# Two layers of gated cross attention and MLP on one core: loads and weight splits at the start, the seam between the layers, and two orders of TensorE's work inside attention stations

## The chip, the cores and the metric

The kernel runs on one core of a Trainium2 chip. Its engines each run their own list of instructions and meet at semaphores: TensorE (PE, matmul and transposes), VectorE (DVE), ScalarE (ACT), GpSimd (POOL), and SyncE (SP), which here only issues DMAs. The metric is the device time of one execution in microseconds (us).

## The reference, cut to what matters

Eight sequences of 512 tokens with 512 features go through two layers. Each layer adds a gated cross attention over 120 context rows, then a gated MLP.

```
x = x + tanh(g_xattn[0]) * L0_xattn(layernorm(x), ctx, ctx, Wq, bq, Wk, bk, Wv, bv, Wo, bo)
x = x + tanh(g_ffn[0])   * L0_ffn(layernorm(x), w1, b1, w2, b2)
x = x + tanh(g_xattn[1]) * L1_xattn(layernorm(x), ctx, seg_id, ...)
x = x + tanh(g_ffn[1])   * L1_ffn(layernorm(x), fast_b, w_fc, w_proj, u, v, gate)

# L0_xattn: 16 heads of 32; only the 12 largest of 120 scores of a query are kept
rel = einsum('bhqd,bhkd->bhqk', q, k) / sqrt(32)
attn = softmax(where(rel < 12th largest of its row, -inf, rel))
out = einsum('bhqk,bhkd->bhqd', attn, v) @ Wo.T + bo
# L0_ffn: one expert for each sequence, 512 -> 2048 -> 512, gelu between
# L1_xattn: q through a rank of 192, k and v through a rank of 128, 64 plain and 64 rotated
#           features a head; a query sees keys seg-2 .. seg alone
scores = (einsum('bqhd,bkhd->bhqk', q_nope, k_nope) + einsum('bqhr,bkr->bhqk', q_rope, k_rope)) / sqrt(128)
# L1_ffn: weights ternarised by row (scale = mean |w|), and a side path of rank 16
h = x @ (tern(w_fc) * scale).T + gate * (x @ v.T @ fast_b.T @ u.T)
y = relu(h)**2 @ (tern(w_proj) * scale).T
```

## The kernel before

**Products.** A matmul of fp32 values is made of three matmuls of fp16 halves, high by high, low by high, high by low: `product`, L701 to L703 in layer 0, L1482 to L1484 in layer 1. A tile therefore has two halves, such as `wkh` and `wkl`; ACT writes the high one, DVE subtracts it and writes the low one.

**Turns and stations.** Each layer is a function, and in it each engine has its list written out by hand as `turn(b, c, nxt)`: a loop over stations `k` that runs the attention of sequence b beside the MLP of sequence c = b−1, and the context (keys and values) of the sequence after. Layer 0 has 43 stations in a turn and 9 turns: the first has no MLP, the last (`b is None`) no attention. Attention works on four tiles of 128 queries by four groups of four heads, 16 steps in all; r = k−15 numbers the later part of a step. `MLP_AT` says which MLP products stand at which station; at some (r = 0, 5, 9, 13, 16, 17 among them) there is none. Stations in the text are those of r.

**A step of layer 0's attention.** PE makes the scores of a step into bank `bS`; ACT copies them (`sc`, L563); DVE finds the 12th largest (L1015, L1018); POOL cuts what lies under it and writes `ex` (L466, L470), one of two buffers, for which it waits until the transposes of two steps ago are done (`cut`); ACT takes the exponentials (L575); PE transposes them into bank `bP` (L780); ACT copies `bP` to `pt` (L584); PE makes the value product from `pt` (L790). At a station PE runs, in this order, the scores of one step, the transposes of `ex` of step r−2 and the value product of step r−3. The transposes wait for the exponentials of r−2 and, since `bP` is a single bank, for `pt` of r−3; the value product waits for `pt` of r−3.

**A step of layer 1's attention.** Here a step needs the query, transposed: PE makes the query `project`, DVE and ACT rotate it, PE transposes it (`q_transpose`, L1631) into `bT`, ACT copies the high half (`l_qkth`, L1420) and DVE the low one (`l_qktl`, L1846). Scores go through DVE's mask and row maximum (L1904, L1907), ACT's negative maximum `l_nb` and exponentials (L1452), PE's transposes of them (L1679), ACT's `l_pt` (L1461) and PE's value product (L1693). At a step s PE runs project(s+6), scores(s), the transposes of exponentials (s−2), q_transpose(s+2), the value product (s−3).

**The start.** SP loads Wk, Wv, Wq and Wo (1 MB each) through two staging areas `wstage`, the third and fourth after the low half of the first and second. POOL issues six small loads (gates, biases), clears tiles and makes `ident`. ACT and DVE scale the constants and split all four weights; PE waits for the identity, four marks of `s_bias` and all four low halves before its first instruction. Then come the three parts of the first context on PE, ACT and DVE (`cxt`, keys, values), and after them station 0.

**The seam.** In layer 0's last turn, beside the last MLP, layer 1's weights are made. SP loads `split` pieces (nine, halves by ACT and DVE) and eight pieces of `w_fc` and `w_proj`, which DVE turns into ternary values (L1087, L1094), PE transposes (`turn_tern`, L851) and ACT copies; `TERN_AT` sets where. The MLP's output has four tiles, in two banks `bM`; tiles 2 and 3 wait until DVE has added tiles 0 and 1 to the residual (`output`, L1048). At the end `fast_side` on PE, DVE and ACT makes `lru`, the side path's scaled `u`, and `gsc`, an output scale. After the last output, `mid` is stored, all engines meet at a barrier, and layer 1 loads its first `cx` and `xin`.

## Time and profile before

| | |
|---|---|
| three runs | 2958.62, 2947.45, 2959.68 us; median 2958.62 |
| the profiled execution | 2955.9 us; its span 2954.1, granted TensorE clock 0.958 of full speed |
| PE | 2602.2 us busy, 88% of the span |
| DVE | 1790.0 us, 61% |
| ACT | 1505.7 us, 51% |
| POOL | 770.4 us, 26% |

The page has the busy time of each engine, the span in 40 slices, the chain of work that ended last, and the groups of instructions. The stages of this kernel have different limits, so the shares of the whole say little; what is needed is the same table for one stretch (windows), and single instructions in order of time with what they waited for (timeline). PE is busy for nine tenths of most slices and for three, seven and eight tenths of the first ones. DMA moves 46 GB/s on the mean.

### The profile page before, as it was taken

Reading aid. Unit: us, or ns where it says so; the run is one execution under the profiler, and the core shown is the slowest. Engines: PE = TensorE matmul, PEld = TensorE weight load, DVE = VectorE, ACT = ScalarE, POOL = GpSimd, SP = SyncE. Lnnn points to the kernel's source line nnn. Section 1 sums busy time; section 2 is a strip of 40 time slices with the busy share of each in tenths; the row PEclk is TensorE's granted clock in tenths of the full one; section 3 lists DMA queues with packets and bytes.
Section 4 is the critical chain, followed back from the end, with each engine's and each line's share of the span. In section 5 each row is a group of like instructions: output and inputs, shape, how many; then the busy total and the mean of one; then the engine's idle time right before and its main releaser. Section 6 shows DMA issues by size and latency. Waiting matters only on the chain.

```text
span 2954.1 us, 45276 instructions
## 1 busy us (share of the span) xinstructions
PE 2602.2 (88%) x15456; PEld 1474.8 (50%) x15456; DVE 1790.0 (61%) x4650; ACT 1505.7 (51%) x4154; POOL 770.4 (26%) x975
## 2 busy tenths in 40 slices
PE   3789999999999999988588989989899898998988
PEld 2545555454646454543364554645546455464453
DVE  3768586767677686847564554645546455464552
ACT  2656474647465564646363443624436344362453
POOL 1807163443527090720110201102011020110200
PEclk8699999999999999999799999999999999999999
DMA  2031312213040403136000000000000000000000
GB/s 85 1 114 34 105 57 85 77 57 104 19 132 12 143 19 115 44 122 213 33 1 18 15 18 11 6 18 15 19 1 16 18 15 19 1 15 18 15 1 15
DMA packets 66901, 134.85 MB, mean 46 GB/s; under 512 B 8074, under 2 KB 9098, under 8 KB 64625
## 3 DMA queue, kind: packets, MB, share of 16 engines
q1 hardware_dynamic: 62032, 123.23, 13.2%
q10 hardware_dynamic: 4224, 8.39, 0.8%
q8 instruction: 125, 2.05, 0.3%
q14 instruction: 104, 0.84, 0.1%
q0 software_dynamic: 416, 0.34, 0.1%
HBM read 106.77 MB, written 16.78 MB: 42 GB/s over the span
## 4 chain that ended last, share of the span: by engine, by line
PE 33%; ACT 8%; DVE 6%; issue 3%; POOL 2%; DMA 0%; POOLq 0%; DVEq 0%; ACTq 0%
ACT l_ex L1452 4%; PE l_bP L1679 2%; PE l_bW L1482 2%; PE l_bT L1631 2%; PE l_bW L1578 2%; PE l_bW L1484 2%; PE l_bW L1483 2%; PE l_bW L1577 2%; PE l_bS L1577 2%; PE l_bS L1578 2%; POOL l_xo L1338 1%; ACT l_pt L1461 1%; PE l_bT L1482 1%; PE l_bT L1502 1%; PE l_bT L1484 1%
## 5 line engine op out<-in xcount | busy, mean ns | idle before, releaser
L466 POOL TENSOR_SCALAR ex<-sc,top 128x120 f32<-128x120 f32 x512 | 360.5, 720 | 352.8 <-DVE top L1018 324.7
L575 ACT ACTIVATE ex<-ex,nb 128x120 f32<-128x120 f32 x512 | 195.7, 383 | 79.7 <-POOL ex L470 77.8
L701 PE MATMUL bM<-w2xh,hxh 128*128 128x512 f16 x512 | 198.9, 388 | 3.7 <-DVE xb L1048 3.7
L1312 POOL TENSOR_TENSOR l_rstd<-l_vare,half 128x1 f32<-128x1 f32 x64 | 41.0, 641 | 610.8 <-DVE l_vare L1749 610.8
L702 PE MATMUL bM<-w2xl,hxh 128*128 128x512 f16 x512 | 198.2, 387 | 0.0
L1452 ACT ACTIVATE l_ex<-l_sc,l_nb 128x120 f32<-128x120 f32 x512 | 195.8, 383 | 4.1
L703 PE MATMUL bM<-w2xh,hxl 128*128 128x512 f16 x512 | 197.3, 385 | 0.0
L470 POOL TENSOR_TENSOR ex<-ex,sc 128x480 f32<-128x480 f32 x128 | 158.1, 1235 | 10.7
L1420 ACT ACTIVATE l_qkth<-l_bT 128x512 f16<-128x512 f32 x128 | 76.5, 598 | 144.8 <-PE l_bT L1631 144.8
L780 PE MATMUL bP<-ident,ex 128*120 128x128 f32 x512 | 86.4, 296 | 58.3 <-ACT pt L584 29.4
L563 ACT ACTIVATE sc<-bS 128x480 f32<-128x480 f32 x128 | 72.8, 569 | 122.9 <-PE bS L703 122.6
L458 POOL TENSOR_TENSOR rstd<-vare,half 128x1 f32<-128x1 f32 x64 | 41.5, 648 | 351.5 <-DVE vare L933 351.5
L1015 DVE MATCH_REPLACE8 rep<-top,sc 128x120 f32<-128x120 f32 x512 | 131.2, 268 | 0.0
L1482 PE MATMUL l_bW<-l_owh,l_aoth 128*128 128x512 f16 x256 | 99.0, 387 | 31.1 <-DVE l_xr L1921 31.1
L1043 DVE TENSOR_TENSOR hxl<-hp,hxh 128x512 f16<-128x512 f32 x128 | 93.9, 734 | 52.8 <-ACT hxh L539 52.8
L1401 ACT ACTIVATE l_rl<-l_bW,l_fsc 128x512 f32<-128x512 f32 x64 | 44.0, 687 | 157.8 <-PE l_bW L1563 157.8
L1829 DVE CAST l_hx1h<-l_rl 128x512 f16<-128x512 f32 x64 | 27.3, 427 | 158.9 <-ACT l_rl L1403 158.9
L1904 DVE TENSOR_TENSOR l_sc<-l_bS,l_pen 128x480 f32<-128x480 f32 x128 | 83.5, 652 | 64.6 <-PE l_bS L1484 64.3
L1401 ACT ACTIVATE l_rl<-l_bS,l_fsc 128x512 f32<-128x512 f32 x64 | 44.0, 687 | 146.7 <-PE l_bS L1563 146.7
L1829 DVE CAST l_hx0h<-l_rl 128x512 f16<-128x512 f32 x64 | 34.5, 538 | 138.8 <-ACT l_rl L1403 138.8
L1846 DVE TENSOR_TENSOR l_qktl<-l_bT,l_qkth 128x512 f16<-128x512 f32 x128 | 88.1, 688 | 48.1 <-ACT l_qkth L1420 46.2
L1018 DVE MAX8 top<-rep 128x8 f32<-128x120 f32 x512 | 107.8, 273 | 14.0 <-DVE rep L1015 0.9
(429 smaller groups left out, 7910.0 us busy)
## 6 DMA issues: line engine op xcount, KB each, us to landing
w1r<-w SPq DMA_DIRECT2D x128, 256.0 KB, 2.7
w2r<-w SPq DMA_DIRECT2D x128, 256.0 KB, 2.7
xin<-x SPq DMA_DIRECT2D x8, 1024.0 KB, 5.7
xb<-xr SPq DMA_DIRECT2D x8, 1024.0 KB, 4.7
mid<-xb ACTq DMA_DIRECT2D x8, 1024.0 KB, 4.4
l_xin<-mid SPq DMA_DIRECT2D x8, 1024.0 KB, 5.5
out<-l_xo SPq DMA_DIRECT2D x8, 1024.0 KB, 4.3
l_stage<-L_ffn_w_fc SPq DMA_DIRECT2D x3, 1024.0 KB, 5.2
```

Of the source, the lines that this page charges most:

```text
L466: ins = nc.gpsimd.tensor_scalar(ex[i % 2][:, j, :], sc[i % NSC][:, j, :], top2[i % NSC][:, j, TOP - 9:TOP - 8], LOWEST, ALU.is_lt, ALU.mult)
L470: nc.gpsimd.tensor_tensor(ex[i % 2][:], ex[i % 2][:], sc[i % NSC][:], ALU.add).then_inc(cut_done.sem, 1)
L575: ins = nc.scalar.activation(ex[i % 2][:, j, :], ex[i % 2][:, j, :], ACT.Exp, bias=nb[:, i % 2, j:j + 1], scale=EXP0, accum_out=rsum[:, i ...
L701: mm(out, lhs(0), rhs(0), start=(k == 0), stop=False)
L702: mm(out, lhs(0), rhs(1), start=False, stop=False)
L703: return mm(out, lhs(1), rhs(0), start=False, stop=(k == n - 1))
L1015: ins = vec.match_replace(rep[:, j, :], top1[s % NSC][:, j, :], sc[s % NSC][:, j, :], LOWEST)
L1018: ins = vec.max(top2[s % NSC][:, j, :], rep[:, j, :])
L1452: ins = nc.scalar.activation(ex[i % 2][:, j, :], sc[i % 3][:, j, :], ACT.Exp, bias=nb[:, i % 2, j:j + 1], scale=EXP1, accum_out=rsum[:, i ...
L1482: mm(out, lhs(0), rhs(0), start=(k == 0), stop=False)
L1577: mm(bM[m % 2][:], w, xtb[0][:, k, :], start=(k == 0), stop=False)
L1578: mm(bM[m % 2][:], w, xtb[1][:, k, :], start=False, stop=False)
```

## The change

The change has four parts.

1. **Start.** POOL makes `ident` first. SP issues cx, Wk, xin, Wq, Wv, Wo without a wait between them, into four staging areas. ACT's and DVE's halves of the weights, the constants, and the three parts of the first context go into stations of the first turn. PE's waits stand where the thing is used first.
2. **Layer 0's attention.** On PE the value product of step r−3 stands ahead of the transposes of exponentials of step r−2.
3. **Seam.** The first three split loads go behind w1's quarters 2 and 3; in the last turn the MLP's output tiles have four banks, and outputs 0 to 2 follow the ternaries; `fast_side` moves into stations 8 to 13 of layer 1's first turn; layer 1's first `xin` and `cx` are loaded in layer 0, into staging areas that the ternaries have left.
4. **Layer 1's attention.** `q_transpose(s+2)` stands right behind scores(s), ahead of the transposes of exponentials.

```diff
-        wstage = [hx[i][:].bitcast(F32)...[:, 0:NK * D] for i in range(2)]
+        wstage = [hx[i // 2][:].bitcast(F32)...[:, i % 2 * NK * D:(i % 2 + 1) * NK * D]
+                  for i in range(4)]
-        TERN_AT = {6: [0], 8: [1], 10: [2], 12: [3], 13: [4], 14: [5], 15: [6, 7]}
+        TERN_AT = {6: [0], 8: [1], 10: [2], 12: [3], 14: [4], 15: [5, 6, 7]}
+        bA = [bM[0], bM[1], bO, bY]
-        STAGED = [(io["L0_xattn_Wk"], wk), (io["L0_xattn_Wv"], wv), (io["L0_xattn_Wq"], wq), (io["L0_xattn_Wo"], wo)]
+        STAGED = [(io["L0_xattn_Wk"], wk), (io["L0_xattn_Wq"], wq), (io["L0_xattn_Wv"], wv), (io["L0_xattn_Wo"], wo)]
+        SPLIT_AT = {0: 1, 4: 2, 6: 3, 8: 4}
+        FIRST_CONTEXT = {0: CX_AT, 6: K_AT, 10: V_AT}
...
 SP
-                if b is None:
-                    hold(x_lo, c, 2 * NT)
-                    for n in range(3):
-                        load_split(n)
                     if c is None:
                         sp.dma_start(cx[0:KEYS, :], io["ctx_1024"][b]).then_inc(ld_c, 16)
+                        load_weight(0)
                     hold(res1, b, 0)
                     sp.dma_start(xin[:], x_v[b]).then_inc(ld_x, 16)
+                    if c is None:
+                        for n in range(1, 4):
+                            load_weight(n)
...
+                        if b is None and m == 3:
+                            hold(x_lo, c, 2 * NT)
+                            for n in range(3):
+                                load_split(n)
...
+                    sp.wait_ge(s_tern, 6)
+                    sp.dma_start(w1.xin[:], mid_v[0]).then_inc(kept.ld_x, 16)
+                    sp.wait_ge(s_tern, 7)
+                    sp.dma_start(w1.cx[0:KEYS, :], io["ctx_1024"][0]).then_inc(kept.ld_c, 16)
...
 PE, layer 0
-            pe.wait_ge(s_setup, 1)
-            pe.wait_ge(s_bias, 4)
-            pe.wait_ge(s_wlo, len(STAGED))
...
-                    if 2 <= r < STEPS + 2:
...
-                            ins = nc.tensor.transpose(bP[0:KEYS, j * P:(j + 1) * P], ex[i % 2][:, j, :], ident[:])
-                        ins.then_inc(pt_ps.sem, 1)
                     if 3 <= r < STEPS + 3:
...
                         ins.then_inc(o_ps.sem, 1)
+                    if 2 <= r < STEPS + 2:
+                        i = r - 2
+                        wait(pe, e_done, b, i + 1)
+                        if i:
+                            wait(pe, pt_copy, b, i)
+                        else:
+                            wait(pe, v_done, b, 1)
+                        for j in range(HG):
+                            ins = nc.tensor.transpose(bP[0:KEYS, j * P:(j + 1) * P], ex[i % 2][:, j, :], ident[:])
+                        ins.then_inc(pt_ps.sem, 1)
...
 DVE, layer 0
-                    vec.scalar_tensor_tensor(xb[:, t, :], bM[t % 2][:], gs[:, 2:3], xb[:, t, :], ALU.mult, ALU.add)\
+                    bank = bM[t % 2] if b is not None else bA[t]
+                    vec.scalar_tensor_tensor(xb[:, t, :], bank[:], gs[:, 2:3], xb[:, t, :], ALU.mult, ALU.add)\
-                    if k in (NM + 7, NM + 8, NM + 15):
-                        output({NM + 7: 0, NM + 8: 1, NM + 15: 2}[k])
+                    out_at = (NM + 7, NM + 8, NM + 15) if b is not None else (NM + 13, NM + 14, NM + 15)
+                    if k in out_at:
+                        output(out_at.index(k))
...
 PE, layer 1
+                    if c is None and 9 <= n < 14:
+                        fast_side(n - 9)
...
+                        if s + 2 < STEPS:
+                            q_transpose(s + 2)
                         if 2 <= s < STEPS + 2:
...
-                        if s + 2 < STEPS:
-                            q_transpose(s + 2)
```

The first place is PE in layer 0, an ordinary station of the first turn's attention. `bS` takes scores, `bP` the transposes of exponentials `ex`, and `bO` the value product of `v` and `pt`. Before:

```order
L701 MATMUL bS<-kbh,qth 128x480
L702 MATMUL bS<-kbl,qth 128x480
L703 MATMUL bS<-kbh,qtl 128x480
L780 MATMUL bP<-ident,ex 120x128 x4
L790 MATMUL bO<-v,pt 128x32 x4
L701 MATMUL bS<-kbh,qth 128x480
```

After:

```order
L707 MATMUL bS<-kbh,qth 128x480
L708 MATMUL bS<-kbl,qth 128x480
L709 MATMUL bS<-kbh,qtl 128x480
L782 MATMUL bO<-v,pt 128x32 x4
L793 MATMUL bP<-ident,ex 120x128 x4
L707 MATMUL bS<-kbh,qth 128x480
```

The value product and the transposes have changed places, between the same scores.

The second place is PE in layer 1, an ordinary station in a turn. `l_bS` takes scores, `l_bP` the transposes of exponentials, `l_bT` the query transposes, `l_bY` the value product and `l_bU` the projection. Before:

```order
L1482 MATMUL l_bS<-l_kch,l_qkth 128x120
L1483 MATMUL l_bS<-l_kcl,l_qkth 128x120
L1484 MATMUL l_bS<-l_kch,l_qktl 128x120
L1679 MATMUL l_bP<-ident,l_ex 120x128 x4
L1631 MATMUL l_bT<-ident,l_qk 128x128 x4
L1693 MATMUL l_bY<-l_vc,l_pt 128x64 x4
L1482 MATMUL l_bU<-l_quwh,l_qcth 128x512
```

After:

```order
L1482 MATMUL l_bS<-l_kch,l_qkth 128x120
L1483 MATMUL l_bS<-l_kcl,l_qkth 128x120
L1484 MATMUL l_bS<-l_kch,l_qktl 128x120
L1631 MATMUL l_bT<-ident,l_qk 128x128 x4
L1699 MATMUL l_bP<-ident,l_ex 120x128 x4
L1711 MATMUL l_bY<-l_vc,l_pt 128x64 x4
L1482 MATMUL l_bU<-l_quwh,l_qcth 128x512
```

The query transposes now stand between the scores and the transposes of exponentials; the projection has kept its neighbours.

The third place is DVE at the end of layer 0. `hp` takes ternary values, `xb` the output with its residual, `l_lru` and `l_gsc` belong to `fast_side`. Before:

```order
L1094 SCALAR_TENSOR_TENSOR hp<-xtb,l_high,w1r 128x2048
L1048 SCALAR_TENSOR_TENSOR xb<-bM,gs,xb 128x512
L1099 COPY l_fsc<-l_scale 128x16
L1100 RECIPROCAL l_inv<-l_scale 128x16
L1102 TENSOR_TENSOR w1x0h<-l_u,l_inv 128x256
L1104 TENSOR_SCALAR w1x0h<-w1x0h,l_gate 128x256
L1106 TENSOR_SCALAR w1x1h<-ident,l_scale 128x128
...
L1112 TENSOR_TENSOR l_lru<-bY,l_lru 16x512
L1154 TENSOR_SCALAR l_gsc<-bO,gt 128x512
L1048 SCALAR_TENSOR_TENSOR xb<-bM,gs,xb 128x512
```

After:

```order
L1089 TENSOR_SCALAR w1r<-xtb,l_low 128x2048
L1096 SCALAR_TENSOR_TENSOR hp<-xtb,l_high,w1r 128x2048
L1049 SCALAR_TENSOR_TENSOR xb<-bM,gs,xb 128x512 x2
L1049 SCALAR_TENSOR_TENSOR xb<-bO,gs,xb 128x512
L1049 SCALAR_TENSOR_TENSOR xb<-bY,gs,xb 128x512
```

All four outputs stand behind the last ternary piece, and `fast_side` is gone from there.

## Rows read from the trace of the kernel before

**Rows 1.** Windows, three stretches: us, busy by engine, granted clock, DMA share, GB/s
```profile
core 0: us, PE busy (x) PEld busy (x) DVE busy (x) ACT busy (x) POOL busy (x), PEclk, DMA share, GB/s
...
31.50:165.00 133.50, 97.55 (x502) 66.47 (x503) 75.09 (x319) 57.95 (x200) 66.53 (x87) 0.74 0.02 7
325.00:485.00 160.00, 150.23 (x841) 83.64 (x839) 113.39 (x376) 95.30 (x264) 70.00 (x88) 0.98 0.24 73
...
1762.00:1948.00 186.00, 167.51 (x1071) 96.62 (x1070) 102.36 (x193) 85.36 (x245) 24.73 (x30) 0.97 0.04 14
```

**Rows 2.** Timeline of the start: start, us, engine, line, out<-in, [idle before <-releaser]
```profile
12.65 1.91 ACT L510 ACTIVATE wkh<-hxh 128x2048 f16<-128x2048 f32 x1
12.66 1.38 DVE L906 SCALAR_TENSOR_TENSOR bow<-hp,bow 1x512 f16<-1x512 f32 x2 [0.93 <-ACT bow L507]
14.59 2.29 DVE L911 SCALAR_TENSOR_TENSOR wkl<-hxh,wkh 128x2048 f16<-128x2048 f32 x1 [0.56 <-ACT wkh L510]
...
31.58 1.03 PE L741 MATMUL bP<-ident,cx 120*128 120x120 f32 x4 [31.58 <-DVE wol L911]
...
45.16 0.69 DVE L929 BATCH_NORM_STATS2 stat<-xin 128x6 f32<-128x512 f32 x1
...
72.09 0.36 PE L701 MATMUL bS<-kbh,qth 128*128 128x480 f16 x1 [1.66 <-DVE qtl L951]
```

**Rows 3.** DMA issues from 0 to 60 us: KB each, us to landing
```profile
hxh<-L_xattn_Wk SPq DMA_DIRECT2D x1, 1024.0 KB, 5.6
hxl<-L_xattn_Wv SPq DMA_DIRECT2D x1, 1024.0 KB, 9.8
...
bk<-L_xattn_bk POOLq DMA_DIRECT2D x1, 2.0 KB, 6.9
```

**Rows 4.** Timeline of PE in layer 0: first turn, then a steady turn
```profile
91.86 1.75 PE L790 MATMUL bO<-v,pt 120*128 120x32 f32 x8
...
405.52 0.98 PE L790 MATMUL bO<-v,pt 120*128 120x32 f32 x8
406.33 0.38 PE L701 MATMUL bM<-w2xh,hxh 128*128 128x512 f16 x1
...
409.97 0.98 PE L790 MATMUL bO<-v,pt 120*128 120x32 f32 x8
...
417.13 0.62 PE L780 MATMUL bP<-ident,ex 128*120 128x128 f32 x4 [1.12 <-ACT pt L584]
```

**Rows 5.** Timeline of POOL and of ACT at the same steady stations
```profile
410.30 2.70 POOL L466 TENSOR_SCALAR ex<-sc,top 128x120 f32<-128x120 f32 x4 [0.41 <-PE bP L780]
413.08 1.20 POOL L470 TENSOR_TENSOR ex<-ex,sc 128x480 f32<-128x480 f32 x1
...
410.43 0.39 ACT L575 ACTIVATE ex<-ex,nb 128x120 f32<-128x120 f32 x1
...
411.96 0.57 ACT L584 ACTIVATE pt<-bP 120x512 f32<-120x512 f32 x1
```

**Rows 6.** Timeline of ACT and PE at layer 1's stations of a steady turn
```profile
1861.40 0.60 ACT L1420 ACTIVATE l_qkth<-l_bT 128x512 f16<-128x512 f32 x1 [1.24 <-PE l_bT L1631]
...
1863.91 0.22 PE L1484 MATMUL l_bS<-l_kch,l_qktl 128*128 128x120 f16 x1
1864.37 0.62 PE L1679 MATMUL l_bP<-ident,l_ex 128*120 128x128 f32 x4 [0.25 <-ACT l_pt L1461]
1864.83 0.60 PE L1631 MATMUL l_bT<-ident,l_qk 128*128 128x128 f32 x4
...
1868.44 0.62 PE L1679 MATMUL l_bP<-ident,l_ex 128*120 128x128 f32 x4 [0.25 <-ACT l_pt L1461]
```

**Rows 7.** Timeline of the seam, and the chain's DMA at layer 1's begin
```profile
1303.68 0.58 PE L701 MATMUL bM<-xtb,w1x2h 128*128 128x512 f16 x1 [5.87 <-ACT hxh L539]
...
1390.26 2.08 DVE L1094 SCALAR_TENSOR_TENSOR hp<-l_stage,l_high,w1r 128x512 f16<-128x512 f32 x3 [5.02 <-PE bT L851]
...
1412.39 0.74 DVE L1048 SCALAR_TENSOR_TENSOR xb<-bM,gs,xb 128x512 f32<-128x512 f32 x1
...
1423.18 0.74 DVE L1048 SCALAR_TENSOR_TENSOR xb<-bM,gs,xb 128x512 f32<-128x512 f32 x1
...
1429.68 3.07 DMA l_cx<-ctx
```

More of the change, by code:

```diff
@@ L143, in __init__ @@
         self.kept = self.end
-        self.u = sb("u", [P, NM, RANK])
+        self.stage = [sb(f"stage{i}", [P, 2048]) for i in range(2)]
         self.ident16 = sb("ident16", [P, P], F16)
         self.vraw = sb("vraw", [P, NK * RANK])
-        self.gate = sb("gate", [P, 1])
-        self.asum, self.scale = sb("asum", [P, 20]), sb("scale", [P, 20])
-        self.high, self.low, self.inv = sb("high", [P, 20]), sb("low", [P, 20]), sb("inv", [P, NM])
-        self.stage = [sb(f"stage{i}", [P, 2048]) for i in range(2)]
+        self.asum, self.high, self.low = sb("asum", [P, 20]), sb("high", [P, 20]), sb("low", [P, 20])
+        end, self.end = self.end, self.kept
+        self.xin = sb("xin", [P, NT, D])
+        self.cx = sb("cx", [P, D])
+        self.kept, self.end = self.end, end
         flat = lambda w: [w[h][:].rearrange("p k n -> p (k n)") for h in (0, 1)]
@@ L432, in _ @@
             prime(pool, [rstd_done, pen_done, cut_done])
+            nc.gpsimd.memset(ident[:], 0.0).then_inc(s_id0, 1)
+            nc.gpsimd.memset(half[:], -0.5).then_inc(s_id0, 1)
+            pool.wait_ge(s_id0, 2)
+            nc.gpsimd.affine_select(out=ident[:], in_=ident[:], compare_op=ALU.not_equal, fill=1.0, base=0,
+                                    pattern=[[-1, P]], channel_multiplier=1).then_inc(s_ident, 1)
             for dst, src in ((gates[:, 0:2], io["g_xattn"]), (gates[:, 2:4], io["g_ffn"]),):
@@ L661, in weights1 @@
                         tern_out(j - 1)
[L662 to L670 removed]
+                for k in range(STATIONS):
+                    if c is None:
+                        if k in SPLIT_AT:
+                            weight_high(SPLIT_AT[k] - 1)
+                        if k in FIRST_CONTEXT:
+                            context(b, FIRST_CONTEXT[k])
+                        if k == 2:
+                            constants()
                     if c is not None:
@@ L1127, in weights1 @@
                         ternary(j)
-                if c is None:
-                    for n in (CX_AT, K_AT, V_AT):
-                        context(b, n)
                 for k in range(STATIONS):
+                    if c is None:
+                        if k in FIRST_CONTEXT:
+                            context(b, FIRST_CONTEXT[k])
+                        if k in SPLIT_AT:
+                            weight_low(SPLIT_AT[k] - 1)
+                        if k == 2:
+                            constants()
                     if c is not None:
@@ L1148, in turn @@
                                 weights1(n)
-                if b is None:
-                    fast_side()
-                    for q in range(4):
-                        fast_low(q)
-                    dve.wait_ge(s_gps, 1)
-                    vec.tensor_scalar(w1.gsc[:], bL[0][:], gt[:, 3:4], None, ALU.mult)
                 if c is not None:
@@ L1198, in layer1 @@
         xtb = pair("xtb", [P, NK, S])
-        cx = sb("cx", [P, D])
         cxt = pair("cxt", [P, NK, KEYS])
@@ L1632, in q_transpose, with fast_side @@
                     ins.then_inc(qt_ps.sem, 1)
+                def fast_side(q):
+                    if q == 0:
+                        pe.wait_ge(s_us, 2)
+                    if 2 <= q < 4:
+                        pe.wait_ge(s_ulo, q - 1)
+                    if q < 4:
+                        for k in range(4):
+                            ins = nc.tensor.transpose(bL[q % 2][0:RANK, k * P:(k + 1) * P], us[:, 4 * q + k, :], ident[:])
+                        ins.then_inc(s_ups, 1)
+                    else:
+                        pe.wait_ge(s_ones, 1)
+                        pe.wait_ge(s_diag, 1)
+                        for j in range(4):
+                            ins = mm(bW[:, j * P:(j + 1) * P], ones, diag[j], start=True, stop=True)
+                        ins.then_inc(s_gps, 1)
                 for n in range(NM):
@@ L1867, in turn @@
                             prepare(i)
+                    if c is None and 8 <= n < 14:
+                        fast_side(n - 8)
                 if b is not None:
```

219 lines of the change are left out of this document (105 added, 114 removed).

## The prediction

> **What bounds the kernel now.** I read the windows by stretch first. In the steady turns of both layers TensorE (PE) is the busiest engine by far: 150.23 of 160.00 us in layer 0, 167.51 of 186.00 in layer 1 [rows 1]. In the first turn, which has no MLP beside its attention, it has 97.55 of 133.50 and a granted clock of 0.74 instead of 0.98. So the kernel is bound by PE's work, plus the places where PE waits: the start, where PE does nothing until 31.58 [rows 2]; the seam between the layers [rows 7]; and small waits inside stations [rows 4, 6]. An edit pays only if it shortens one of these. The profiled execution took 2955.9 us (span 2954.1, 1.8 around it); the median of the three runs is 2.7 higher. All sums are against 2955.9; the forecast may be compared with either, the runs themselves being 12 apart. About 0.5%, 15 us, is what a measurement of this kernel can tell from no change.
>
> **Start.** Before, PE's first matmul waits for the low half of the fourth weight; contexts then run from 31.58 to 45.16 (13.58) and station 0 of the attention begins; the first scores come at 72.09, 26.93 later [rows 2]. After, the loads of all four weights go out without waiting for a staging area, only Wk must be split before station 0, and contexts are spread over stations 0, 6 and 10. Wk's load landed 5.6 us after its issue before [rows 3]; with some 2 of preparation ahead of it, an estimate, Wk is there at about 7.5 to 8. Its high half is 1.91 on ACT, its low half 2.29 on DVE [rows 2]: station 0 begins at about 12.5, an estimate. From there to the scores it is 26.93 as before, plus what was pulled into the stations: the contexts' 13.58 less some 2.3 for the context's own transposes and halves (1.03 [rows 2] and two evictions of the size of pt's 0.57 [rows 5]), the low half of Wq 2.29, and the constants, about 2.0 (1.38 for the two instructions of bow [rows 2], the rest for five shorter ones, an estimate). With nothing overlapped that is 12.5 + 26.93 + 11.3 + 2.3 + 2.0 = 55.0, a gain of 17. With the contexts wholly inside the chain's gaps it is 43.7, a gain of 28. The statistics chain before the scores is a ping-pong of DVE, POOL and PE with gaps on each, so I take a little better than half overlapped: scores at 49, **−23** (−17 to −28).
>
> The vectors of constants are issued on POOL's queue while SP's queue carries 1 MB pieces; bk landed 6.9 us after its issue beside Wv, which took 9.8 [rows 3]. After, 5 MB lie on SP's queue at once. The constants are used first at station 2, some 8 us after that, so a delay of half that size is hidden.
> The Trainium skill (DMA: Bandwidth & Descriptors, "Queues, rings and completion order") says that each DMA engine goes round the queues it has work for, a packet at a time, so a small load does not queue behind a large one of another queue. By that nothing is added; were the constants behind the five weights, the start would give some 3 less. The 6.9 beside 9.8 agrees with the page.
>
> **Layer 0, value product ahead of the transposes.** Per station PE runs scores(r), transposes of exponentials (r−2), value product (r−3). The value product waits for the eviction pt(r−3), and the transposes for the exponentials (r−2), and also for pt(r−3), whose bank bP they overwrite. ACT runs the exponentials of r−2 before pt(r−3) (1.53 from 410.43 to 411.96, then 0.57 [rows 5]). So both wait for the same eviction, and the new order fills no wait: the trace names pt as releaser of the transposes wherever they wait [rows 4]. What it does is to start the transposes later by one value product, 0.81 (405.52 to 406.33), and with them POOL's cut, which waits for these transposes to give back ex (POOL waits 0.41 for bP at 410.30 [rows 5]). PE's own work is unchanged. Where does the lag surface?
> Beside the MLP a station takes 4.45 (405.52 to 409.97 [rows 4]), POOL's cut 3.98 (410.30 to 414.28 [rows 5]). The cut ends 0.81 later, the exponentials and pt follow by some 0.3 to 0.8; pt was done at 412.53, some 1.4 ahead of PE's next transposes (0.43 ahead of a value product that stands one station after 409.97, so at 413.99). Nothing is lost. Behind two stations without MLP the cover is gone: at r=6, where the transposes wait 1.12 [rows 4], and at r=17 (r=10 and r=14 have the output projection in front instead). There I put +0.5 each, between nothing and 0.81. Bounds of the two together: nothing (the lag is absorbed there too), and 0.81 at each with 0.4 more until the next full station, about 2. **+1.0 a turn, 7 turns: +7** (0 to +14).
> In the first turn POOL is the pace, 3.98 a station, and the ring cut → exponentials → pt → value → transposes → cut stands against it. From the end of a cut: 0.1 + 1.53 + 0.57 + 0.1, then value 0.81 and transposes 0.62, is 3.7, just below 3.98. At the lower clock the value product takes 1.75 (91.86 [rows 4]) and four transposes 1.03 (31.58 [rows 2]), and the ring is 5.1, over 3.98; half of the excess is shared by the two ex buffers, +0.5 for each of the 7 to 11 stations that run at that clock: **+4** (0 to +8).
>
> **Seam.** (a) In layer 0's last turn PE waits 5.87 for a gelu that waits for w1's quarters, queued behind layer 1's split loads [rows 7]. Now quarters 2 and 3 go first, and the split loads, late by 2 MB, become the next wait: −3 (−2 to −6). (b) In the middle, outputs and ternary tiles take turns on DVE and PE (DVE waits 5.02 for PE's transposes at 1390.26 [rows 7]). With four output banks PE no longer waits for DVE's outputs, and three outputs go behind the ternaries: −4 (0 to −6). (c) At the end `fast_side` lies between output 2 and output 3: 1412.39 to 1423.18, 10.8 [rows 7]; it leaves, but four outputs of 0.74 now stand there together, 2.7 more than one, with less of the slack of (b): −9 (−6 to −10). (d) Layer 1's first chain begins with 3.07 of DMA for cx [rows 7]; cx is loaded before the barrier: −2.7. (e) `fast_side` goes into layer 1's first turn at stations 8 to 13: four pieces of four transposes, two evictions (0.57 each by pt) and a low half of about 0.7 (as output's 0.74), each between k_nope products that themselves ping-pong with ACT and DVE: +1 each, and 0.5 for the gain row: +4.5 (+1 to +8). Sum **−14** (−7 to −19).
> The new load of layer 1's x (1 MB) is issued before `mid` is stored (1 MB on ACT's queue); its area is free some 10 us earlier, against the 5.6 of such a load [rows 3], so I cost it at nothing; if it were late, up to 5 of (c) is lost.
> The Trainium skill (Trainium Kernel Development and Optimization, Key Constraints) says that DMAs of SP, ACT and POOL share the same 16 engines. By that the store before the barrier could be stretched by the x load, at worst by the whole of it; no row of before shows the two together.
>
> **Layer 1, query transposes behind the scores.** A station repeats every 4.07 (1864.37 to 1868.44 [rows 6]). PE stands still for 0.41 of it: the last score product is issued at 1863.91, they follow each other at 0.05, and the next work is at 1864.37, waiting for pt. Then come the ex transposes and only then the q transposes, whose eviction ACT has awaited for 1.24 (1861.40), and behind which stand nb, four exponentials and pt. So each station is one loop: pt → ex transposes → q transposes → eviction 0.60 → exponentials → pt. Moved ahead, the q transposes fill PE's 0.41 of idling and leave that loop. What is late next is PE itself, 4.07 − 0.41 = 3.66. Some six stations of a turn gain 0.4 each, the first two together about 1 (there ACT's wait is the 1.24 of 1861.40), the middle ones, where DVE's mask and rotation set the pace, nothing. **−3.4 a turn, 8 turns: −27.** From below: if the DVE pace holds in all but the first stations, −1.5 a turn, −12; from above 0.41 × 13 and the 1 less one, −4.3 a turn, −34. project(s+6) moves in the text only: on PE it still follows the value product of the step before and precedes scores(s).
>
> **Sum:** −23 + 4 + 7 − 14 − 27 = −53, so 2955.9 − 53 = 2903.
>
> **Rivals.**
> *Layer 0's order is free* (no lag surfaces): no +11, so 2892. For it: pt is 1.4 ahead of need at full stations. Against: the r=6 and r=17 waits are waits for pt already.
> *Layer 1's loop merely changes hands.* With the q transposes in front, their low half on DVE comes earlier, but the scores' mask, their row maximum and the rotation stand on the same DVE; if these set 4.07, the gain of 27 falls to nothing: 2930. Against: DVE is busy 102.36 of 186.00, PE 167.51 [rows 1].
> *The change does not do what it says at the ends.* The loads land one after the other, Wk shares the engines with four others and lands at 15 rather than 8, and the seam only swaps one wait for another: start −13, seam −4, hence 2923; with layer 1 also at its lower bound of −12, 2938.
> *The other side: value-first costs its whole length in layer 0.* If POOL's ring (cut 3.98, exponentials 1.53, pt 0.57, value 0.81, transposes 0.62 and some 0.5 of waits, 8.0 in all) needs more than two PE stations, since ex has two buffers, each station grows by the 0.81: 16 stations × 8 turns × 0.81 = 104, against which −64 remain: 2996. It decides from 2 × 4.45 = 8.9 on. There is 0.9 in hand at the steady stations, so this needs all of my handing-over times to be twice too small.
>
> **How the numbers follow.** Forecast (each term near its middle, 2903, own range 2888 to 2920): 0.57. Layer 0 free, 2892: 0.16. Layer 1 without gain, 2930: 0.15. Ends that give less, 2923 to 2938: 0.08. Other side, 2996: 0.04. The range leaves out the other side and the outer part of the ends and of the free case: 2880 to 2934. Faster by over 0.5% means under 2944: all but the other side, and the part in which two of the rivals meet (layer 1 without gain while the ends fall short by 20, 2950: 0.05 out of the 0.15): faster 0.91, same 0.05, slower 0.04.
>
> **What would show it.** Right: station 0's statistics near 12.5 and scores near 49; layer 0's steady stations still 4.45 with PE's waits at r=6 near 1.5 and at r=17 near 2.2; the 5.87 gone or about 3; no l_lru on DVE before the barrier; layer 1's stations 3.7 with PE's wait for pt gone. Wrong: a PE wait for pt at ordinary stations of layer 0 (the other side); layer 1's stations still at 4.07 with scores waiting for the low half of q; the first scores later than 55.

## The result, and the profile after

The changed kernel takes 2933.42 us, median of five runs (2926.99 to 2934.51), against 2958.62 of the kernel before in the same five rounds (2947.45 to 2960.65). The ratio is 0.992 with an interval of 0.9898 to 0.9942. By the medians that is 25 us faster, by the ratio 24, where 53 was forecast. The measured 2933.42 lies at the very end of the range given, 2934: the direction was right, the size was not.

The profiled execution after has a span of 2925.2 us, 28.9 less than before. Where that comes from is read by cutting both spans at the same events, the issues of the loads of x (layer 0), of `mid`'s last store, and of layer 1's loads:

| stretch (us) | before | after | difference | forecast |
|---|---|---|---|---|
| start and first turn, to the second load of x | 165.4 | 145.3 | −20.1 | −19 |
| six steady turns of layer 0 | 958.3 | 984.6 | **+26.3** | +6 |
| seventh steady turn, last turn, to the last store of `mid` | 300.3 | 289.0 | −11.3 | −15 |
| seam's end and layer 1's first turn, to its second load | 141.2 | 139.3 | −1.9 | −1.6 |
| six turns of layer 1 | 1119.6 | 1100.2 | −19.4 | −20.4 |
| end | 269.3 | 266.8 | −2.5 | −3.4 |

(The forecast's terms are divided over the stretches as its text places them.) One row is far off: layer 0's steady turns, the only place where the value product's new order stands alone. Windows of these six turns, before and then after (columns as in [rows 1]):

```profile
165.40:1123.70 958.30, 896.87 (x5009) 500.32 (x5008) 682.55 (x2255) 571.23 (x1585) 420.67 (x528) 0.98 0.24 74
```

```profile
145.30:1129.90 984.60, 916.45 (x5010) 510.64 (x5009) 674.35 (x2255) 571.03 (x1585) 421.35 (x528) 0.96 0.23 72
```

PE runs the same instructions and is busy 19.6 longer with them; it stands still for 6.7 more. So the waiting alone came out near the forecast +6, and the larger part is slower work at a lower mean clock, 0.96 instead of 0.98.

**The start.** These are rows of the timeline after, at the places of [rows 2], and the DMA issues of its first 40 us (KB each, us to landing):

```profile
3.69 1.03 PE L743 MATMUL bP<-ident,cx 120*128 120x120 f32 x4 [3.69 <-DMA cx<-ctx]
...
7.34 1.91 ACT L514 ACTIVATE wkh<-hxh 128x2048 f16<-128x2048 f32 x1 [4.30 <-DMA hxh<-L_xattn_Wk]
...
10.32 2.28 DVE L910 SCALAR_TENSOR_TENSOR wkl<-hxh,wkh 128x2048 f16<-128x2048 f32 x1
...
13.47 0.69 DVE L926 BATCH_NORM_STATS2 stat<-xin 128x6 f32<-128x512 f32 x1 [0.87 <-DMA xin<-x]
...
47.90 0.38 PE L707 MATMUL bS<-kbh,qth 128*128 128x480 f16 x1 [1.31 <-DVE kbl L971]
```

```profile
hxh<-L_xattn_Wk SPq DMA_DIRECT2D x1, 1024.0 KB, 6.1
...
hxl<-L_xattn_Wo SPq DMA_DIRECT2D x1, 1024.0 KB, 18.8
...
bk<-L_xattn_bk POOLq DMA_DIRECT2D x1, 2.0 KB, 7.6
```

The first scores come at 47.90 instead of 72.09. Station 0 begins at 13.47 and not at 12.5, since x itself, queued behind Wk, is what lands last; the contexts hid a little better than assumed. The constants landed in 7.6 us beside a queue whose last weight took 18.8. The Trainium skill (DMA: Bandwidth & Descriptors, "Queues, rings and completion order") says that a DMA engine goes round the queues it has work for, packet by packet; the 7.6 beside 18.8 agrees.

**Layer 0's steady turn.** Windows of one steady turn, of the kernel before and then of after:

```profile
481.70:642.20 160.50, 150.72 (x842) 84.05 (x841) 114.15 (x377) 95.15 (x265) 70.14 (x88) 0.98 0.24 75
```

```profile
468.50:632.10 163.60, 152.88 (x842) 85.08 (x841) 112.51 (x377) 95.09 (x265) 69.90 (x88) 0.97 0.23 73
```

The turn is 3.1 longer, and 2.2 of that is PE's busy time: the same 842 instructions take longer, at a granted clock of 0.97 instead of 0.98. Where in the turn? The wait at r=17, timeline of PE, before and after, and behind it the windows of the 5 us before, at and behind the wait:

```profile
626.09 0.62 PE L780 MATMUL bP<-ident,ex 128*120 128x128 f32 x4 [1.61 <-ACT pt L584]
```

```profile
614.24 1.08 PE L782 MATMUL bT<-v,pt 120*128 120x32 f32 x8 [2.35 <-ACT pt L596]
```

```profile
620.40:625.40 5.00, 4.08 (x27) 2.66 (x25) 0.69 (x1) 3.12 (x16) 3.27 (x5) 1.00 0.00 0
625.40:630.40 5.00, 4.31 (x28) 2.90 (x29) 0.72 (x2) 1.62 (x4) 0.00 (x0) 1.00 0.00 0
630.40:635.40 5.00, 4.25 (x28) 2.60 (x28) 4.31 (x9) 1.06 (x2) 0.56 (x1) 1.00 0.01 2
```

```profile
608.50:613.50 5.00, 3.39 (x24) 2.42 (x22) 0.76 (x2) 3.11 (x14) 3.41 (x5) 1.00 0.01 2
613.50:618.50 5.00, 4.26 (x20) 2.39 (x21) 0.69 (x1) 1.76 (x5) 0.00 (x0) 0.73 0.00 0
618.50:623.50 5.00, 5.00 (x31) 3.21 (x30) 2.64 (x7) 1.06 (x2) 0.56 (x1) 0.93 0.00 2
```

The three upper windows are before, the three lower ones after. The wait grew from 1.61 to 2.35, by 0.74; the forecast put half a microsecond there. (At r=6 it grew from 1.12 to 1.33, the row under this paragraph; half a microsecond was put there too.) Behind the longer wait at r=17 the granted clock reads 0.73 and 0.93, where it had stayed at 1.00: for 2.7 + 0.7 = 3.4 us PE ran at the lower level, 1.2 GHz instead of 2.4 (five microseconds at 0.73 are 2.7 at one half). That is 1.7 us more for the same work. In the kernel before such a stretch stands behind r=17 in one of the six turns, in after in all six.

```profile
564.79 1.08 PE L782 MATMUL bO<-v,pt 120*128 120x32 f32 x8 [1.33 <-ACT pt L596]
```

**The seam and layer 1.** The stall of 5.87 is now 3.96, at another quarter of w1. At the end DVE runs its four outputs together from 1416.17 to 1418.89, with nothing of `fast_side` between. One term came out at nothing: cx, loaded before the barrier. The chain of waits at layer 1's begin, after, in place of the 3.07 of DMA in [rows 7]:

```profile
1324.12 0.58 PE L707 MATMUL bM<-xtb,w1x1h 128*128 128x512 f16 x1 [3.96 <-ACT hxh L551]
```

```profile
1416.17 1.40 DVE L1049 SCALAR_TENSOR_TENSOR xb<-bM,gs,xb 128x512 f32<-128x512 f32 x2
1417.49 0.74 DVE L1049 SCALAR_TENSOR_TENSOR xb<-bO,gs,xb 128x512 f32<-128x512 f32 x1
1418.15 0.74 DVE L1049 SCALAR_TENSOR_TENSOR xb<-bY,gs,xb 128x512 f32<-128x512 f32 x1
```

```profile
1424.65 3.09 issue
1427.74 1.05 PE l_bT L1512 x4
```

PE begins 3.09 after the first instruction behind the barrier with nothing to wait for that the trace shows, as long as the DMA had taken. From the last store of `mid` to PE's first instruction of layer 1 it is 8.8 in both kernels. So the load had run beside a start of PE that takes as long; only its name was on the chain.

In layer 1 a station behaves as drawn. Timeline of PE after, an ordinary station, at the place of [rows 6]:

```profile
1854.49 0.61 PE L1631 MATMUL l_bT<-ident,l_qk 128*128 128x128 f32 x4
1854.93 0.60 PE L1699 MATMUL l_bP<-ident,l_ex 128*120 128x128 f32 x4
1855.37 1.00 PE L1711 MATMUL l_bY<-l_vc,l_pt 120*128 120x64 f32 x8
...
1858.13 0.61 PE L1631 MATMUL l_bT<-ident,l_qk 128*128 128x128 f32 x4
```

There is no wait left and the period is 3.64, forecast 3.66, instead of 4.07.

### The profile page after: what moved, and what is told of

Read it like the earlier page. It is cut to its first block, busy times and chain, and to the rows that moved or that the text cites. A ratio compares the mean times of both kernels' runs of the same rounds, so it can differ in the third digit from the quotient of the medians.

```text
span 2925.2 us, 45276 instructions
## 1 busy us (share of the span) xinstructions
PE 2612.9 (89%) x15456; PEld 1485.5 (51%) x15456; DVE 1776.3 (61%) x4649; ACT 1505.1 (51%) x4154; POOL 770.4 (26%) x974
## 4 chain that ended last, share of the span: by engine, by line
PE 36%; DVE 7%; ACT 4%; issue 2%; POOL 2%; POOLq 0%; DVEq 0%; ACTq 0%
PE l_bW L1482 2%; PE l_bW L1483 2%; PE l_bW L1484 2%; PE l_bW L1578 2%; PE l_bW L1577 2%; PE l_bS L1577 2%; PE l_bT L1631 2%; PE l_bS L1578 2%; PE l_bO L1711 2%; PE l_bP L1699 1%; POOL l_xo L1330 1%; PE l_bT L1482 1%; ACT l_ex L1452 1%; PE l_bT L1502 1%; PE l_bT L1484 1%
## 5 line engine op out<-in xcount | busy, mean ns | idle before, releaser
L707 PE MATMUL bM<-w2xh,hxh 128*128 128x512 f16 x480 | 189.8, 395 | 0.0
L708 PE MATMUL bM<-w2xl,hxh 128*128 128x512 f16 x480 | 189.3, 394 | 0.0
L709 PE MATMUL bM<-w2xh,hxl 128*128 128x512 f16 x480 | 188.1, 392 | 0.0
L1393 ACT ACTIVATE l_rl<-l_bW,l_scale 128x512 f32<-128x512 f32 x64 | 44.0, 687 | 155.8 <-PE l_bW L1563 155.8
L1393 ACT ACTIVATE l_rl<-l_bS,l_scale 128x512 f32<-128x512 f32 x64 | 44.0, 687 | 147.8 <-PE l_bS L1563 147.8
L1324 POOL COPY l_kch<-l_kch 64x1800 f16<-64x1800 f16 x8 | 13.5, 1682 | 365.1 <-DVE l_kcl L1828 365.1
```

Of the source, the lines that this page charges most:

```text
L707: mm(out, lhs(0), rhs(0), start=(k == 0), stop=False)
L708: mm(out, lhs(0), rhs(1), start=False, stop=False)
L709: return mm(out, lhs(1), rhs(0), start=False, stop=(k == n - 1))
```

## The experiments

**Undoing, and doing alone, the order in layer 0.** Two kernels, run on the same chip with the next two (before: 2949.80 there). e1_l0_old is the changed kernel with the two blocks of PE's station exchanged back (its diff is below, cut: the block of the transposes moves ahead of the value product's); e2_l0_only is the kernel before with the opposite exchange:

```diff
+                    if 2 <= r < STEPS + 2:
...
                     if 3 <= r < STEPS + 3:
...
-                    if 2 <= r < STEPS + 2:
...
```

> The changed kernel with one part undone: in layer 0 the transposes of exponentials stand ahead of the value product again. Theory A (value-first is what cost the missing 28 us: a longer wait of PE at r=17, and after it a stretch at the lower granted clock in every steady turn): 2902 to 2908, steady turns of layer 0 back at 160.5 us instead of 163.7 to 167, two stretches of lower clock a turn instead of three. Rival B (the steady turns got slower through something else, as loads that now fall elsewhere): 2925 to 2935, turns still 163 or more.

Measured: 2903.11 (2901.72 to 2904.76), ratio to before 0.9836 (0.9819 to 0.9852). The six steady turns take 958.5 us, as before, with two stretches of lower clock in each instead of three. Theory A.

> The kernel before with this one part alone: value product ahead of the transposes in layer 0. Theory A: 2985 to 2995, that is 28 to 36 slower than before, of which about 4 in the first turn and 3 to 4.5 in each steady turn. The prediction on record priced it at 11 in all: 2970. Rival B: 2955 to 2965.

Measured: 2986.52 (2977.11 to 2991.96), ratio 1.0115 (1.0089 to 1.014), 37 us slower. The six steady turns take 982.5, 24.2 more than before, and the start up to the second load of x 8.2 more. Theory A again. Done alone or taken out, this one exchange costs 30 to 37 us by the medians and 25 to 34 by the ratios to before, two to three times the 11 of the forecast. All the rest of the change together is worth 47 (2949.80 to 2903.11), where the forecast had 64.

**Where in the turn.** e3_tail_old puts the old order back at r=16 and 17 only, e9_old_from_13 from r=13 on:

```diff
+                    for part in ((transposes, values) if r >= 16 else (values, transposes)):
+                        part()
```

> The changed kernel, but from r=16 on the transposes of exponentials stand first again, in layer 0 (two stations of a turn, r=16 and r=17). Theory A1 (the loss sits at the end of the attention: the wait at r=17 goes from 2.35 back to about 1.6 and the lower clock after it goes): 2912 to 2918, steady turns about 161. Theory A2 (the loss is spread over all stations of the turn): 2927 to 2933.

Measured: 2931.46 (2926.67 to 2941.58). Nothing is regained: the number is A2's. Its reason, a loss spread over all stations, is not what the trace shows. The row at r=17, now a transpose again, still waits, and behind it the clock falls in five of the six turns:

```profile
621.61 0.62 PE L795 MATMUL bP<-ident,ex 128*120 128x128 f32 x4 [2.40 <-ACT pt L596]
```

> The changed kernel with layer 0's old order from r=13 on (value first only for r=3 to 12). If the wait at r=17 is long because the lag is handed on from station to station and is gone after two or three stations of old order: wait back to about 1.6, no lower clock behind it, 2904 to 2916. If the lag made by the stations up to r=12 stays for the rest of the turn: 2927 to 2936, as from r=16 on.

Measured: 2917.16 (2914.76 to 2920.43), just above the upper end of the first case. The wait at r=17 is back:

```profile
610.09 0.63 PE L795 MATMUL bP<-ident,ex 128*120 128x128 f32 x4 [1.61 <-ACT pt L596]
```

So the lag is handed on from station to station. The reading that fits is that transposes that start 0.81 late make POOL's cut late, this the exponentials and pt, and that it takes a few stations of the old order until the 0.47 that a station has in hand (4.45 against POOL's 3.98) has worked it off. Two stations at the end are too few, the five from r=13 on are enough. What is left against e1_l0_old is 14 us by the medians and 11 in the six steady turns (969.1 against 958.5). There the wait at r=6 is still the longer one, 1.32 to 1.83, and the clock still falls behind r=6 in one turn and behind r=17 in two, though the wait there is 1.61 and 1.79.

**Is it the waiting or the clock?** e4_fill17 leaves the new order and gives PE useless work in the wait at r=17:

```diff
+                    if r == 17 and c is not None:
+                        wait(pe, s_copy, b, STEPS)
+                        for _ in range(8):
+                            mm(bS[:], wo[0][:, 0, 0:P], wo[0][:, 0, :], start=True, stop=True)
```

> The changed kernel with eight extra matmuls of 512 columns (1.7 us of PE work whose result nobody reads) put into PE's wait at r=17 of every steady turn of layer 0. If most of the loss is the lower clock that follows the wait: the stretch of lower clock behind r=17 goes, about 2 us a turn, 2917 to 2923, though PE has more to do. If the loss is the waiting itself: 2933, no change; if the matmuls get in the way of the eviction that ends the wait: slower, 2936 to 2942.

Measured: 2908.55 (2902.96 to 2914.45), ratio 0.9861 (0.9838 to 0.9883): with eight matmuls more in each steady turn, and the same wait for pt at its end, this is 25 us less than the changed kernel by the medians and 17 by the two ratios to before. Timeline of PE and the windows around it:

```profile
608.23 1.89 PE L777 MATMUL bS<-woh 128*128 128x512 f16 x8
610.73 1.08 PE L786 MATMUL bT<-v,pt 120*128 120x32 f32 x8 [0.61 <-ACT pt L596]
```

```profile
606.00:611.00 5.00, 4.39 (x31) 2.95 (x28) 0.69 (x1) 3.11 (x13) 2.40 (x3) 1.00 0.00 0
611.00:616.00 5.00, 5.00 (x36) 3.54 (x36) 1.54 (x3) 0.75 (x2) 0.00 (x0) 1.00 0.01 3
616.00:621.00 5.00, 4.26 (x33) 2.58 (x32) 3.49 (x8) 1.29 (x3) 0.56 (x1) 1.00 0.01 2
```

The clock stays at 1.00 where it had read 0.73 and 0.93, and the six turns take 960.3 instead of 984.6. It is more than the 10 to 16 expected, because other stretches of lower clock were gone as well: the one behind the wait at the turn's start (2.16, the same in after) in three turns, and in the last two turns the one behind r=6 and half of the one behind r=2. A window behind the wait at the turn's start and one behind the wait at r=2, which kept its stretch:

```profile
479.80:486.80 7.00, 6.97 (x33) 3.20 (x34) 4.98 (x12) 5.48 (x8) 1.71 (x2) 1.00 0.87 295
543.50:550.50 7.00, 6.92 (x33) 3.94 (x34) 6.69 (x25) 5.04 (x19) 5.64 (x7) 0.76 0.15 37
```

So in the steady turns most of what the order costs is not waiting but the clock.

**Filling the other waits.** These kernels build on e1_l0_old. e5_fill_l0 fills the waits of layer 0 behind which its clock still fell, e8_fill_both two waits of layer 1 besides.

```diff
+                    if r == 2:
+                        for _ in range(14):
+                            mm(bO[:], wo[0][:, 0, 0:P], wo[0][:, 0, :], start=True, stop=True)
...
+                    if k == 0 and b is not None and c is not None:
+                        wait(pe, k_full, b, 1)
+                        for _ in range(8):
+                            mm(bS[:], wo[0][:, 0, 0:P], wo[0][:, 0, :], start=True, stop=True)
...
 layer 1, e8_fill_both only
+                        if s == 22:
+                            wait(pe, masked, b, STEPS)
+                            for _ in range(8):
+                                mm(bS[:], ow[0][:, 0, 0:P], ow[0][:, 0, :], start=True, stop=True)
...
+                        if s == 25:
+                            for _ in range(11):
+                                mm(bS[:], ow[0][:, 0, 0:P], ow[0][:, 0, :], start=True, stop=True)
```

> The run e1_l0_old (layer 0's old order) with extra matmuls, whose results nobody reads, in the two waits of a layer-0 turn that a stretch of lower clock still followed there: eight (1.7 us) ahead of the MLP's first product, which waits 2.16, and fourteen (3.0 us) ahead of the first transposes of exponentials, which wait 3.46. If the lower clock comes from these waits: no such stretch left in the steady turns, 1.7 us less for each, 14 of them, 2876 to 2886. If the clock falls for another reason: 2900 to 2906.

Measured: 2900.50 (2898.61 to 2905.49). The first case failed, and the number is the second's: 3 us below e1_l0_old's 2903.11 by the medians and 6 by the ratios to before, whose intervals overlap. Row and windows of e5_fill_l0:

```profile
551.80 0.62 PE L785 MATMUL bP<-ident,ex 128*120 128x128 f32 x4 [2.23 <-ACT pt L596]
```

```profile
471.20:551.80 80.60, 77.26 (x385) 37.93 (x386) 62.59 (x179) 57.49 (x131) 27.30 (x32) 1.00 0.39 128
551.80:557.80 6.00, 6.00 (x27) 3.12 (x28) 5.55 (x30) 2.51 (x11) 5.83 (x8) 0.72 0.02 4
557.80:601.90 44.10, 42.54 (x268) 27.43 (x266) 31.72 (x143) 28.05 (x112) 36.39 (x47) 1.00 0.00 1
```

Up to r=6 the turn runs at full clock and is 2.2 shorter (80.60 against 82.80 in e1_l0_old). But from r=2 to 6 POOL's cuts set the pace: they follow each other without a gap, one in 4.4. A PE that is faster there waits longer at r=6, 2.23 instead of 1.12, and in the turn shown the clock falls behind that wait. In the six turns it falls three times there and three times behind r=17, where the wait is 1.6. The stretch had moved, and took back most of the 2.2.

> As e5_fill_l0, and in layer 1 too: eight extra matmuls ahead of the last output projection (it waits 2.16) and eleven ahead of the last transposes of x (2.82). If the lower clock there, 3.4 and 6.8 us of half speed a turn, comes from these waits: turns of 184.3 fall to about 179, 2840 to 2855. If a shorter wait that is left (1.25 to 1.97) brings the clock down anyhow: 2870 to 2886.

Measured: 2877.32 (2869.26 to 2881.02), 23 us below e5_fill_l0 and in the range of the second case. Layer 1's six turns take 1085.9 us instead of 1105.9, so the gain there is real, but they are at 181.0 a turn and not at 179. In three of them a stretch of lower clock is left, behind a wait of 1.97 that was not filled. Two turns of e8_fill_both, with and without it:

```profile
1712.90:1894.70 181.80, 168.82 (x1093) 97.35 (x1092) 101.78 (x194) 85.43 (x245) 24.66 (x30) 0.99 0.04 14
1894.70:2074.90 180.20, 167.20 (x1093) 96.78 (x1092) 101.46 (x194) 85.44 (x245) 24.69 (x30) 1.00 0.04 14
```

So the distance to the expected 2855 comes from both layers.

> The run e8_fill_both with eight more extra matmuls (1.7 us) in the wait at r=6 of layer 0's steady turns. There the wait had grown from 1.12 to 2.23 once the wait at r=2 was filled, and the stretch of lower clock had moved to behind r=6 or r=17. If that is why filling layer 0's waits gave only 2.6 us: the stretch goes, 1.7 us a turn, 2862 to 2868. If the clock falls at another place of the turn instead: 2873 to 2880.

Measured: 2867.59 (2866.48 to 2869.88), 9.7 less than e8_fill_both, by filling r=6 too (eight matmuls into bank `bT1`). The number is as expected. In the profiled executions 7.1 of the gain lie in the six steady turns (960.9 to 953.8), and 3.9 in the first turn, which this edit does not touch; behind r=17 the clock still falls in five of the six turns, at a wait of 1.6 to 1.8.

> The run e8_fill_both without the fourteen matmuls at r=2: of layer 0's waits only the one at the MLP's start is filled. If the lower clock behind r=2 costs nothing, because GpSimd's cut sets the pace of the stations r=2 to 6 and PE waits at r=6 for what it gained, and if the wait at r=6 then stays at 1.12 with no lower clock behind it: 1.7 us a turn below e8_fill_both, 2862 to 2870. If filling r=2 was worth its 1.7 us a turn: 2877 to 2890.

Measured: 2883.31 (2878.62 to 2886.23). The first case fell, and the number is the second's. With the matmuls at r=2 left out, the wait at r=6 is 1.12 as I had said, but in the turn shown the clock falls behind r=2 for longer than it had in e1_l0_old and again behind r=6; windows of e11_fill_less:

```profile
463.00:537.00 74.00, 71.36 (x340) 33.62 (x338) 51.99 (x115) 43.28 (x75) 9.40 (x12) 1.00 0.44 146
537.00:543.00 6.00, 4.07 (x12) 2.06 (x13) 5.49 (x27) 5.56 (x22) 5.92 (x8) 0.59 0.13 43
543.00:556.50 13.50, 13.46 (x78) 7.90 (x75) 12.01 (x47) 8.42 (x33) 10.68 (x14) 0.93 0.19 61
556.50:562.50 6.00, 4.92 (x22) 2.86 (x23) 5.66 (x31) 3.59 (x15) 5.83 (x9) 0.72 0.00 1
```

So the length of a wait alone does not say whether the clock falls behind it: 1.12 did it here, 1.6 did not in e1_l0_old and did in e10_fill_more; 2.16 did it in most turns of the kernel before and did not in e4_fill17.

**All waits filled, in either order.** e12_fill_all adds six matmuls at r=17 to e10_fill_more; e13_all_value_first is the same with the value product first.

> The run e10_fill_more (layer 0's old order) with six more extra matmuls (1.3 us) in the wait of 1.6 at r=17, behind which the last stretch of lower clock of a steady turn lay. If that wait brings the clock down there: no stretch left in layer 0's steady turns, 1.7 us a turn less, 2855 to 2861. If it moves on to another place: 2865 to 2870.

Measured: 2859.19 (2855.90 to 2863.10), ratio to before 0.9687 (0.9673 to 0.9701). As expected: in the steady turns no stretch of lower clock is left. They take 947.7, 6.1 less than in e10_fill_more.

> The same as e12_fill_all with the value product ahead of the transposes of exponentials, as in the changed kernel: what that order costs when the waits are filled with matmuls. If most of its 30 us were lower clock and only the longer waits themselves are left (0.2 and 0.74 a turn and some in the first turn): 6 to 10 more than e12_fill_all. If the order costs its 30 us through waits: 25 to 35 more.

Measured: 2875.54 (2872.50 to 2877.62), 16 more. Between the two cases. The six steady turns of e12_fill_all and of e13_all_value_first:

```profile
139.30:1087.00 947.70, 925.24 (x5225) 512.73 (x5224) 682.86 (x2255) 569.15 (x1585) 426.06 (x528) 1.00 0.24 75
```

```profile
148.30:1101.00 952.70, 927.46 (x5226) 518.84 (x5225) 682.89 (x2255) 569.81 (x1585) 425.58 (x528) 1.00 0.24 74
```

With the clock at 1.00 throughout, the order costs 5.0 in the six turns, 0.8 a turn: 2.8 of it PE's standing still, 2.2 its busy time. Without the fillings it had cost 26.3 there. Another 9 of the 16 lie in the first turn (148.4 against 139.3), whose waits are not filled but for the one at r=2. Not all of these 9 need be the order's: e5_fill_l0, e8_fill_both, e10_fill_more and e12_fill_all have the same first turn, and it takes 141.6, 144.4, 140.5 and 139.3 in them.

**Layer 1's part.** e6_l1_old is the changed kernel with `q_transpose(s+2)` back behind the transposes of exponentials.

> The changed kernel with layer 1's query transposes back behind the transposes of exponentials. If these are worth what the prediction said (3.4 us a turn): 2957 to 2962. If what the trace shows net of longer stretches at the lower clock (21 over seven turns and about 3 in the first): 2952 to 2958, turns of 185.6 to 186.5. If the layer-1 gain came from elsewhere: 2930 to 2936.

Measured: 2950.75 (2946.01 to 2954.74), ratio 0.9987 (0.9977 to 0.9996), a little under the second case; 17 above the changed kernel's median, and 20 by the two ratios to before (0.0067 of 2955). Its profile has the six turns of layer 1 at 1119.9 against 1100.2, the end at 269.2 against 266.8, and the stretch before them at 143.6 against 139.3: 26 in the profiled executions. So the part is worth 17 to 26, at or below the forecast's 27. It depends on the execution: layer 1's six turns take 1120 in each of the three profiles with the old order there, and 1100 to 1106 in the six with the new one and no fillings in layer 1.

## Why the prediction was wrong, step by step

**What held.** The start: −24.2 to the first scores, forecast −23. Part of that closeness is luck: station 0 began 1.0 later than assumed, and from there to the scores it took 34.4 instead of 36.5. Layer 1: the loop over pt and the query transposes was read rightly, 3.64 a station, and two turns with the same granted clock, before and after, are these (windows):

```profile
1657.90:1843.50 185.60, 167.09 (x1073) 95.83 (x1072) 102.36 (x193) 85.35 (x245) 24.69 (x31) 0.98 0.04 14
```

```profile
1650.00:1831.40 181.40, 165.61 (x1074) 95.98 (x1073) 101.89 (x193) 85.44 (x245) 24.82 (x31) 0.98 0.04 14
```

That is −4.2, more than the forecast −3.4; over six turns it is −3.2 a turn, since most turns of after are at 0.97. So the −3.4 was met by two misses that offset each other, a larger gain at the stations and a lower clock. The mechanism of layer 0's order: it fills no wait and hands a lag of 0.81 to POOL that surfaces at r=6 and r=17; with the clock held it costs 0.8 a turn, forecast 1.0. (That the transposes wait for pt wherever they wait is too wide a reading: at r=2 they wait 3.47 for the exponentials. No value product stands there, so nothing hangs on it.) In the first turn the order costs 1.1 to 9.1 by the three pairs of kernels that differ in nothing else (145.3 and 144.2; 173.6 and 165.4; 148.4 and 139.3), forecast +4; as the same first turn varies by 5 between kernels, these runs neither confirm nor refute the 4.

**The step that failed** is the term "+1.0 a turn, 7 turns: +7" of layer 0. It measured +26.3 over six turns in the profiled executions (+24.2 in e2_l0_only). The working said that PE's own work is unchanged and priced a longer wait by its length. The waiting came out as said, 6.7 in six turns; but the same work took 19.6 longer. The working took the mean granted clock of the steady turns, 0.98 [rows 1], as given, and did not ask where the missing 0.02 lie: they are short stretches of half speed, most of them right behind PE's longest waits. Lengthening the wait at r=17 from 1.61 to 2.35 added one more such stretch in nearly every turn. In the turn shown the two longer waits, 0.95, and the stretch, 1.7, make up most of the 3.1. In the last two of the six, 4.5 and 8.5 longer than before, the lower clock lasted longer behind r=2 and came behind r=6 too; windows of after, behind these two waits:

```profile
872.70:880.00 7.30, 7.28 (x27) 3.76 (x28) 6.89 (x27) 4.18 (x15) 5.59 (x7) 0.60 0.12 36
892.10:899.00 6.90, 6.89 (x23) 4.07 (x24) 5.81 (x32) 2.61 (x11) 5.51 (x7) 0.51 0.01 2
```

The mechanism was right, then, and its waits were (at r=6 1.33, forecast near 1.5; at r=17 2.35, forecast near 2.2); the size missed by what follows a wait. The upper bound of the term, +14, was a bound on waiting alone. That the clock, and not the exchange as such, is the larger part is shown by e4_fill17 and by the pair e12_fill_all and e13_all_value_first, where the clock is held and the 26.3 shrink to 5.0.

The order is not the whole miss. Of the 29 that are missing by the ratio, some 14 are the order's (25 instead of 11, by e1_l0_old) and some 15 the rest's (48 or so instead of 64). Between the profiled executions of before and after, 20 of 24 lie in the six steady turns of layer 0.

**Smaller misses.** They account for a part of these 15 alone; the remainder is not placed. The seam gave less: (a) 1.9 of stall instead of 3; (d) nothing instead of 2.7, because PE's own start behind the barrier takes as long as the DMA that was on the chain. The two stretches around the seam gave −13.2; without the seventh steady turn (170.2 against 168.7, +1.5) and the query transposes of layer 1's first turn (−4.3 by e6_l1_old) −10.4 remain for it, forecast −14. `fast_side`'s price in layer 1 was not measured by itself. The load of layer 1's x, whose lateness was costed at nothing, was issued at 1406.8 and took at most 6.5, so it had landed before `mid`'s store at 1418.9. The rival "other side" had the right place, POOL's ring in layer 0, but a price, the whole 0.81 at all stations, and a condition that the trace does not show: ordinary stations are at 4.48 instead of 4.45.

**What stays open.** Which waits bring the clock down. At r=17 of layer 0 a wait of 2.3 to 2.5 was followed by it in all six turns of after and in five of e3_tail_old; one of 1.6 to 1.8 in one turn of the kernel before, in none of e1_l0_old and in five of e10_fill_more. So what lies before and between the waits counts too, and no rule comes out of these runs. The Trainium skill (TensorE: Matmul & The Clock Gate, Part 1) says that the unit that sets the clock watches how busy the array has been, in a rhythm of its own that does not start with the kernel. The spread of the kernel before, 2947 to 2961 with the same instructions, and its steady turns of 158.6 to 162.4 in one execution, fit that; no run here tests it.

## What to carry to other kernels

Price a longer wait of TensorE by its length and by the work behind it: look at the granted clock in windows of a few microseconds behind the long waits of the kernel before, and for each wait that a change lengthens reckon with one such stretch more, at half its length (here 1.7 for a stretch of 3.4). Do not take a threshold from the length of the wait: here 1.6 was followed by the lower clock in some turns and not in others. Before exchanging two steps, look at what each waits for: if both wait for the same event, the exchange fills no wait and delays one of them, and the delay should be followed round the ring of buffers until a station has slack to absorb it. A transfer at the head of a chain is worth nothing to remove if something without a record, such as an engine's own start behind a barrier, runs beside it for as long.

## What the runs showed that I had not expected

Useless matmuls in TensorE's waits made the kernel faster: 2903.11 without them, 2859.19 with some 36 more in a steady turn of layer 0 and 19 in a turn of layer 1, at a mean granted clock of 0.979 instead of 0.956. That kernel, with the old order in layer 0, beats both the kernel before (0.9687) and the changed one (2933.42). Filling only some waits moves the stretch of lower clock to another one. By the medians two filled waits in a layer-0 turn gave 3 us, the third 10 more and the fourth 8; the six steady turns themselves take 958.5 with none filled, 957.9 and 960.9 with two (e5_fill_l0, e8_fill_both), 953.8 with three and 947.7 with four.
